# First feed-forward loads, weight splits and logits placed elsewhere in the last attention turn

**Profiler page.** The page is one execution under the profiler, slowest core; times in us unless marked ns, Lnnn a source line. Parts: engine busy times, 40 slices in busy tenths (PEclk is TensorE's granted clock), DMA queues, the critical chain, the costliest instruction groups (busy, mean ns, idle before and its releaser), DMA issues.

```text
span 1508.3 us, 24312 instructions
## 1 busy us (share of the span) xinstructions
PE 1303.1 (86%) x8529; PEld 1049.6 (70%) x8576; DVE 1044.4 (69%) x2740; ACT 696.2 (46%) x2024; POOL 446.4 (30%) x472
## 2 busy tenths in 40 slices
PE   0776699999999999999996699999998598998884
PEld 0665477777777777777774577777776487787773
DVE  8984578887878787888874678999999233333331
ACT  1993265665555656565653533333332123333332
POOL 2993211111101111111011014555557422233222
PEclk9998699999999999999997799999999799999998
DMA  4364455444445544433336123622221246677773
GB/s 151 73 124 91 100 148 144 131 135 137 136 144 162 163 126 113 126 113 107 103 85 186 51 77 136 245 94 92 89 87 60 66 144 222 213 245 230 240 231 83
DMA packets 104473, 203.63 MB, mean 135 GB/s; under 512 B 23697, under 2 KB 40593, under 8 KB 103456
## 3 DMA queue, kind: packets, MB, share of 16 engines
q1 hardware_dynamic: 78384, 165.68, 36.4%
q0 software_dynamic: 24688, 35.35, 8.9%
q10 hardware_dynamic: 1280, 1.05, 0.3%
HBM read 105.02 MB, written 81.07 MB: 123 GB/s over the span
## 4 chain that ended last, share of the span: by engine, by line
PE 51%; DVE 16%; DMA 12%; ACT 11%; issue 5%; POOL 3%; SPq 2%; ACTq 0%; POOLq 0%; DVEq 0%
PE pj L747 15%; DMA out_h<-y,xg 7%; PE pj L758 6%; PE pg L1023 4%; PE py L1124 4%; PE pu L1023 4%; PE pta L815 3%; ACT turned L151 2%; ACT scaled L150 2%; PE s L799 2%; DVE p L652 2%; DMA xg<-slot_rows 2%; DVE tl L592 2%; POOL out_h L1438 2%; PE ptb L815 2%
## 5 line engine op out<-in xcount | busy, mean ns | idle before, releaser
L747 PE MATMUL pj<-wh_qkv,xh 128*128 128x512 f32 x384 | 162.8, 424 | 16.6 <-DVE tl L592 9.0
L480 POOL DMA_DIRECT2D stack<-tl x128 | 63.9, 505 | 361.4 <-DVE tl L592 358.0
L747 PE MATMUL pj<-wh_qkv,xl 128*128 128x512 f32 x384 | 153.6, 400 | 0.0
L747 PE MATMUL pj<-wl_qkv,xh 128*128 128x512 f32 x384 | 153.3, 399 | 0.0
L1438 POOL DMA_INDIRECT out_h<-y,xg x64 | 89.8, 1404 | 212.7 <-ACT y L1521 107.8
L1547 DVE COPY xTe<-px 128x320 f32<-128x320 f32 x64 | 28.4, 486 | 176.8 <-PE px L1459 176.8
L991 POOL DMA_INDIRECT slot_rows<-xn,slots x128 | 126.7, 990 | 49.2 <-issue 37.8
L652 DVE TENSOR_SCALAR p<-p,rden 128x128 f32<-128x128 f32 (+1 forms) x512 | 135.8, 318 | 6.8
L514 ACT ACTIVATE p<-s,nbias 128x128 f32<-128x128 f32 x256 | 90.5, 369 | 101.9 <-DVE nbias L642 101.9
L331 PE MATMUL psk<-q,cw 64*64 64x128 f32 x1024 | 65.8, 279 | 61.1 <-DVE q L284 59.1
L331 PEld LDWEIGHTS psk<-q,cw 64*64 64x64 f32 x1024 | 58.8, 136 | 67.9 <-POOLq L316 46.2
(11 more groups left out here) (222 smaller groups left out, 3572.7 us busy)
## 6 DMA issues: line engine op xcount, KB each, us to landing
stack<-th SPq DMA_DIRECT2D x252, 128.0 KB, 3.9
stack<-tl POOLq DMA_DIRECT2D x128, 128.0 KB, 3.8
wg<-in_gate SPq DMA_DIRECT2D x32, 512.0 KB, 4.3
wu<-in_up SPq DMA_DIRECT2D x32, 512.0 KB, 6.0
wd<-in_down SPq DMA_DIRECT2D x32, 512.0 KB, 7.0
slot_rows<-bare SPq DMA_DIRECT2D x8, 1320.0 KB, 6.8
xg<-slot_rows SPq DMA_DIRECT2D x32, 330.0 KB, 3.6
hres<-h_dram SPq DMA_DIRECT2D x16, 512.0 KB, 5.0
```

Of the source, the lines that this page charges most:

```text
L480: g.dma_start(stack[t.other][part * DH:(part + 1) * DH, k, h].bitcast(F32), tl[h * DH:(h + 1) * DH, k].bitcast(F32)).then_inc(low_stacked, 16)
L747: last = mm(dst, a, b, start=(m == 0), stop=(m == len(parts) - 1))
```

**Old kernel.**

| | before |
|---|---|
| median of 3 runs | 1513.45 us (1511.98 to 1513.57) |
| the profiled execution's own time | 1510.08 us |
| its span | 1508.3 us |
| PE busy | 1303.1 us (86%) |
| DVE busy | 1044.4 us (69%) |
| ACT busy | 696.2 us (46%) |
| POOL busy | 446.4 us (30%) |
| chain that ended last, PE's share | 51% |

**Reference program.**

```python
h = ssm(x, ...)                                   # 16 batches x 256 rows x 512
h = h + attention(layernorm(h), wq, wk, wv, wo)   # 16 heads of 32, causal, rotary
x = layernorm(h)
scores = sigmoid(x @ router_w.T)                  # 32 experts; groups, top 4, capacity 160
out = experts(x[slots]) * slot_weight             # silu(x@Wg) * (x@Wu) @ Wd
shared = (silu(x @ shared_gate.T) * (x @ shared_up.T)) @ shared_down.T
h = h + out + shared
```

**Change tried.** SP issues the load of x and that of the router weights ahead of the last turn's store, as soon as the first scores of that turn are done; the other four small loads and the third weight come behind the turn. ACT rounds the router weights one head group later and waits for their load alone. DVE does the first two weight splits behind the last head group; statistics, normalisation and the splits of x come one head group sooner, and all four transposes of x lie in the turn (chunks 0 and 1 in the third group, 2 and 3 in the fourth). The logits of block 0 are computed between the last weighing and the last output projection, which therefore waits until their bank is free.

```diff
         for t in turns:
+            if t.last:
+                sp.wait_ge(s_full, (NB - 1) * (NG * 3) + 1)
+                ffn.sp_head(sp)
             body(t)
-        sp.wait_ge(s_full, (NB - 1) * (NG * 3) + 1)
-        ffn.sp_head(sp)
+        ffn.sp_after(sp)
         store(NB - 1, LAST + 1)
...
-                if t.b == NB - 2 and g == 3:
-                    ffn.lower_w(dve, 0)
...
         split_out(NB * NG - 1, NG - 1)
+        ffn.dve_between(dve)
         for u in range(2):
             add(NB - 1, u, LAST)
...
         weigh(NB * NG - 1, NG - 1, 1)
+        ffn.pe_between(pe)
...
     def sp_head(sp):
         load_x(sp, 0)
-        for dst, src in ((rw, rw_in), (bias, bias_in), (tri, tri_in), (ones, ones_in), (iota, iota_in)):
+        sp.dma_start(rw[:], rw_in[:]).then_inc(rw_loaded, 16)
+
+    def sp_after(sp):
+        for dst, src in ((bias, bias_in), (tri, tri_in), (ones, ones_in), (iota, iota_in)):
             sp.dma_start(dst[:], src[:]).then_inc(small_in, 16)
         sp.wait_ge(x_in[0], 16)
         sp_weights(sp, 2)
...
-            if n == 0 and c >= 2:
-                pe.wait_ge(pj_free[b], NB * 7)
+            if n < 2 and c < 2:
+                pe.wait_ge(pj_free[b], NB * 7 - 1 + n)
...
     def logits(pe, n):
         b, before = tp_use("lg", n)
-        pe.wait_ge(w_split, 3)
+        if n == 0:
+            pe.wait_ge(rw_split, 1)
...
     def pe_head(pe, g, k):
-        if (g, k) == (3, 1):
+        if (g, k) == (2, 0):
             turn_x(pe, 0, (0, 1))
+        if (g, k) == (3, 0):
+            turn_x(pe, 0, (2, 3))

     def free_bank(pe, u):
-        pe.wait_ge(tp_free[u], 1)
+        pe.wait_ge(tp_free[u], (3, 2)[u])
+
+    def pe_between(pe):
+        logits(pe, 0)

     def pe_after(pe):
-        turn_x(pe, 0, (2, 3))
-        logits(pe, 0)
...
     def act_head(act, g):
-        if g == 0:
-            act.wait_ge(small_in, 80)
+        if g == 1:
+            act.wait_ge(rw_loaded, 16)
             nc.scalar.activation(rwh[:], rw[:], ACT.Copy).then_inc(rwh_done, 1)
+        if g == 2:
+            raise_x(act, 0, (0, 1))
         if g == 3:
-            raise_x(act, 0, (0, 1))
+            raise_x(act, 0, (2, 3))

     def act_after(act):
-        raise_x(act, 0, (2, 3))
         keep_logits(act, 0)
...
     def dve_head(dve, g):
         if g == 0:
-            lower_w(dve, 1)
             ch.did(v.memset(carry[:], 0.0))
+            statistics(dve, 0)
         if g == 1:
             dve.wait_ge(rwh_done, 1)
-            v.tensor_tensor(rwl[:], rw[:], rwh[:].bitcast(F32), ALU.subtract).then_inc(w_split, 1)
-            statistics(dve, 0)
+            v.tensor_tensor(rwl[:], rw[:], rwh[:].bitcast(F32), ALU.subtract).then_inc(rw_split, 1)
+            normalise(dve, 0)
         if g == 2:
-            normalise(dve, 0)
+            lower_x(dve, 0, (0, 1))
         if g == 3:
-            lower_x(dve, 0, (0, 1))
+            lower_x(dve, 0, (2, 3))
+
+    def dve_between(dve):
+        lower_w(dve, 0)
+        lower_w(dve, 1)

     def dve_after(dve):
-        lower_x(dve, 0, (2, 3))
+        dve.wait_ge(small_in, 64)
         lower_w(dve, 2)
```

More of the change, by code:

```diff
@@ L898, in feed_forward @@
     two = lambda name: [sem(f"{name}{u}") for u in range(2)]
-    small_in, w_in, w_split, chain = sem("small_in"), [sem(f"w_in{k}") for k in range(3)], sem("w_split"), sem("ffn_dve")
+    small_in, rw_loaded, rw_split = sem("small_in"), sem("rw_loaded"), sem("rw_split")
+    w_in, w_split, chain = [sem(f"w_in{k}") for k in range(3)], sem("w_split"), sem("ffn_dve")
     wh_done, rwh_done, pool_set, tok_set = sem("wh_done"), sem("rwh_done"), sem("pool_set"), sem("tok_set")
@@ L1047, in scores @@
         pe.wait_ge(tp_free[b], before)
+        if n == 0:
+            pe.wait_ge(pj_free[b], NB * 7)
         pe.wait_ge(lgT_ready, n + 1)
@@ L1057, in gate_or_up @@
         if n == 0 and f == 0:
+            pe.wait_ge(w_split, k + 1)
             pe.wait_ge(exp_done, (NB * NG - 1) * 3 + 1 + k)
@@ L1108, in pe_program @@
             if n == 0:
-                pe.wait_ge(w_split, 4)
+                pe.wait_ge(w_split, 3)
             for q in range(TQ):
@@ L1376, in feed_forward @@
     stage.sp_head, stage.act_head, stage.dve_head, stage.pe_head = sp_head, act_head, dve_head, pe_head
+    stage.sp_after, stage.dve_between, stage.pe_between = sp_after, dve_between, pe_between
     stage.dve_after, stage.pe_after, stage.free_bank = dve_after, pe_after, free_bank
```

**After the run.** Change in run time: -0.37%.

The changed kernel takes 1507.34 us (median of 20 runs, 1500.70 to 1512.82) where the kernel before takes 1512.35 us in 20 runs beside it (1505.69 to 1517.74). The ratio is 0.9963, with a 95% interval of 0.9949 to 0.9977: 0.37% faster, 3.5 to 7.7 us. The forecast was 1501.0 us, 12.5 us less than before.

The account below looks back on a forecast made before the run. No engine was taken as full: a PE, ACT and DVE chain, about 8.5 us a head group, held up by loads, paces the last attention turn. 3 + 8 + 1.5, about 12.5 us, gives 1501.0 us, between 1496.0 and 1506.5.

Parts of the forecast that it names:

- The step on this wait: Second head group of the last attention turn: ACT waiting one group later, for router weights alone, removes about 8 us.
- The step on the first weight split: Moved from ahead of the output projection's last piece, it readies operands about 6 us sooner; the scores keep about 5.
- The step on the x load: Issued at about 807, x lands at 814 to 817, DVE wants it at about 812: 3 us gain instead of 5.
- The end: Output projection to first gate: transposes and splits, 3 us, move away; bank copy, 1.3 us, exposed; about 1.5 us gain.
- A feed-forward that keeps the gain: The feed-forward behind the turn, bound by PE, should keep the gain of about 12.5 us.
- The way to no gain: x lands only near 828 us and the first block's later loads hold the next statistics some 4 us: 1514 us.

**Why the forecast had the direction and missed the size.**

Times inside the turn come from two pairs of profiles, one execution of each kernel: the first pair is the kernel before and the changed one, the second pair the same two with the expert stage left out. "The first stretch" runs from ACT's last copy of a projection to DVE's maxima of the first scores of the last attention turn.

**Main cause of the gain.** In the kernel before, ACT waited 9.44 us for the last of five small loads before the exponentials of the second head group of the last attention turn, and DVE idled 8.79 us behind it (timeline of ACT, kernel before):

```profile
830.49 0.31 ACT L1154 ACTIVATE rwh<-rw 128x128 fp32r<-128x128 f32 x1 [9.44 <-DMA iota<-in_iota]
```

ACT needed only the router weights, and those only later. With that wait alone narrowed to the router weights and moved one group later, all else as before, the kernel took 1505.07 us against 1509.82 us (0.6 to 6.6 us less, by the interval of the ratio), and the time from the second group's maxima to the third's fell from 16.72 to 11.61 us; in the whole change it fell to 11.40. With the wait for all small loads put back into the changed kernel, it was 14.56 us, 1.6 us of which are a scaling of probabilities that ran beside POOL's rounding of a weight, and the kernel took 1507.35 us against 1508.38 us (from 4.4 us less to 0.8 us more, so that no gain is clear). Each of these kernels was run beside the kernel before on the same chip, which is why the kernel before has more than one time.

**The step on this wait named the right mechanism, and the term was mis-sized.** The forecast said that about 8 us would go. The interval between the second and the third group's maxima lost 5.3 us, in both pairs of profiles. Two new costs filled the rest. ACT now rounds the router weights behind its copies of the second group, and DVE waits 2.56 us for them before it may normalise x. The normalisation, so delayed, meets POOL's rounding of the third weight (824.21 to 826.38) and takes 3.48 us where it took 1.91; the second pair shows the same 2.56 and 3.48 us. With DVE's router split moved behind the first splits of x, both vanished: the interval was 8.13 us, 8.6 less than before. So in the turn the 8 us were there to be had, and this change kept 5. That kernel took 1501.02 us against 1508.38 us, 7.4 us less, but in whole times it is not told apart from the changed one (ratios 0.9950 and 0.9963, with overlapping intervals).

**The step on the first weight split failed.** The forecast said that taking it out from ahead of the output projection would make the first scores 5 us sooner. The first stretch became 3.1 us shorter in one pair of profiles and 1.0 in the other, and with the split put back alone it was 9.89 us, as without it (9.90), and the kernel took 1504.29 us against 1509.82 us. Beside the wait for the split runs another: the scores read stacks whose last piece lands only at 804.39 us, and PE, no longer held by DVE, stood idle 3.48 us for them (3.69 us in the second pair). The forecast had named this bound but charged it with 1 of 6 us only, and it took one slow landing of the weight (11.6 us from issue to rounding; 10.7, 9.7 and 8.8 us in three other profiles with the split in its old place) for the usual one. With the weight ready after these 11.6, 10.7, 9.7 and 8.8 us the first stretch took 13.03, 11.14, 9.89 and 9.84 us; in four profiles with the split elsewhere it took 8.04 to 10.42 us. So moving the split is worth something only where the weight lands late.

**The step on the x load erred in its reason.** It was to arrive late, at 814 to 817 us, and cost 2 us. DVE began its statistics at 813.14 us without waiting for it, so it had landed within 6.4 us of its issue at 806.76. What the group pays is the statistics themselves, about 3 us from 813.14 to 816.10, where the second split of 2.28 us had been; the stretch from the first to the second maxima grew by 0.6 us in one pair and 1.2 in the other. These two steps together were put into the sum as 3 us; they measured 2.5 us (3.1 - 0.6) in the first pair, which is near by luck, as a gain and a cost that were both too large cancelled, and nothing (1.0 - 1.2) in the second.

**The end held in the first pair, and an entry was missing.** The forecast gave 1.5 us for the end, where two of the transposes move into the head group and the logits come between the last weighing and the output projection. From the last split to the first gate the two pairs show 1.7 and 3.3 us of gain; in the second, the kernel before ran part of that stretch at a lower clock (0.79 from 858 to 866 us, against 1.00 in the first pair). But the first transposes of x and their splits now lie in the third group, which took 0.8 and 1.0 us longer; the fourth took 0.8 us longer in the second pair, in which PE's mean granted clock was 0.82 in that group and not 0.89. The sum had no entry for this.

**The sum.** The forecast added up to 12.5 us. By terms, the stretch from ACT's last copy of a projection to the first gate gained 3.1 - 0.6 + 5.3 - 0.8 + 1.7, about 8.8 us, in the first pair, and the second 1.0 - 1.2 + 5.3 - 1.0 - 0.8 + 3.3, about 6.6 us; the whole kernel gained 5.0 us, with 3.5 to 7.7 as the interval. The first pair seemed to lose 6.3 us again in the expert stage. That is not part of the change: with the expert stage left out of both, the kernels took 1199.54 and 1194.18 us, 5.4 us apart. The rest of the gap is a matter of single executions: eight profiles begin this stretch between 796.86 and 800.34 us although nothing ahead of the turn was changed, and the 20 times of each kernel span 12 us. Whether the typical gain in the turn is 6.6 us or nearer 5 stays open. A feed-forward that keeps the gain was right: 46.5 us from first gate to first slots in every kernel.

**The way to no gain** that the forecast named was x landing near 828 us; in the changed kernel it had landed by 813.14 us, and no run shows it late.

**What to carry to other kernels.**

Before pricing a wait that is to be removed, list what else ends just behind it on every engine in the chain: here the landing of the stacks took over from the split, which was worth 3.1 us in one pair of profiles, 1.0 in the other, and nothing when it alone was put back. When a piece of work is moved one step later, look for who consumes it in its old place; a consumer left there turns the removed wait into a new one, here 2.56 us. And take the length of a DMA wait from more than one execution: the same 1 MB load was ready 8.0 to 11.6 us after its issue in eight profiles.

**What the runs showed of the hardware that was not expected.**

DVE's normalisation (four tensor_scalar instructions, 128x512 f32 each, operands in SBUF) took 3.48 us while POOL rounded a weight of 128x2048, and 1.91 us where POOL was idle in that stretch: in the kernel before, also with only ACT's wait narrowed to the router weights, and in the changed kernel with DVE's router split moved behind the first splits of x and with the wait for all small loads put back. It is one instruction that pays: in the changed kernel the longest of the 32 took 2117 ns with a median of 541 ns, 1.58 us more, while POOL's rounding took 2.17 us and not 1.89 (in the second profile of the changed kernel, without the expert stage, the longest took 2114 ns and the rounding 1.92 us):

```profile
L1224 DVE TENSOR_SCALAR xn<-xn,mv,rstd x32: 532/541/2117, 824.1 to 1112.4; 128x512 f32<-128x512 f32 x32
```

The same shows in the kernel before, where four smaller tensor_scalar on the probabilities took 1.33 us beside POOL's third rounding (839.56 us) and 0.88 us otherwise (timeline of DVE):

```profile
832.44 0.88 DVE L652 TENSOR_SCALAR p<-p,rden 128x128 f32<-128x128 f32 x4
...
840.78 1.33 DVE L652 TENSOR_SCALAR p<-p,rden 128x128 f32<-128x128 f32 x4
```

With the wait for all small loads put back into the changed kernel, the same four took 2.51 us beside the rounding, one of them 1914 ns where the median of the four is 284 ns.

The Trainium skill, page "SBUF — State Buffer", section "Who interferes with whom", states that VectorE in a two-port mode, which tensor_scalar can enter, and GpSimd share a pair of ports, and that whichever comes second is blocked until the other's instruction is over. The trace agrees: one instruction is long and the three beside it are not, as with a lock and unlike a bandwidth that is shared out.
